# Folding the attention weights by split parts, with the bias as a row, and another order of the first chunk

### Which function is being tuned?

```python
x = x + 0.5 * ffn(layernorm(x))
x = x + attention(layernorm(x))
x = x + 0.5 * ffn(layernorm(x))

# ffn: weights = softmax of the two largest router scores, 0 for the other experts
hidden = silu(einsum('bsd,efd->bsef', x, w_gate)) * einsum('bsd,efd->bsef', x, w_up)
out = einsum('bsef,edf,bse->bsd', hidden, w_down, weights)

# attention: 16 query heads over 4 key and value groups, each of size 128
Q, K, V = x @ WQ.T + bQ, x @ WK.T + bK, x @ WV.T + bV     # K and V repeated 4 times
scores = einsum('btd,bsd->bts', Q, K)                      # summed over all heads, causal mask
Z = einsum('bts,bsd->btd', softmax(scores) / sqrt(128), V)
out = Z @ proj
```

### What was edited?

Fold: the weights `wk`, `wv`, `wq`, `proj` and the biases `bv`, `bq` are split into high parts (ScalarE, in the last chunk) and low parts (GpSimd, behind its last token weights), and each fold product is three matmuls on the parts. The score bias is one row product instead of 24 products of one column; VectorE turns the row into a column by a mask and a sum. The six additions over the repeats, and those of `bq`, move from behind GpSimd's loop into its steps 3 to 6, which run during chunks 1 to 4. `raw_dn` shares its memory with `wq` and `proj`, whose load waits for it. First chunk: gate 0 comes ahead of the router scores, the third block (gate 2, up 2) ahead of the token weights of the chunk, gate 3 and up 3 ahead of the next chunk's scores; ScalarE and VectorE follow that order.

```diff
 # SyncE
-                    for n in ("wq", "wk", "wv", "proj", "bq", "bk", "bv"):
+                    for n in ("wk", "wv", "bq", "bk", "bv", "wq", "proj"):
+                        if n == "wq":
+                            sp.wait_ge(wlow, DN_READY)
...
 # GpSimd
+                for c in range(2, CHUNKS):
+                    prep.rstd_of(pool, c)
+                    prep.token_weights(pool, c - 1, wb_made)
+                    if c == 3:
+                        pool.wait_ge(att_in, 16 * 9)
+                        nc.gpsimd.tensor_copy(fold.aw["wk"][:, :, D], load["attn"]["bk"][0]).then_inc(wk_ready, 1)
+                        nc.gpsimd.memset(fold.aw["wk"][:, :, D + 1], 0.0).then_inc(wk_ready, 1)
+                        add_head_group(0, 0)
+                    elif c == 4:
+                        add_head_group(0, 1)
+                        add_head_group(0, 2)
+                    elif c == 5:
+                        add_head_group(1, 0)
+                        add_biases()
+                    elif c == 6:
+                        add_head_group(1, 1)
+                        add_head_group(1, 2)
             prep.token_weights(pool, CHUNKS - 1, wb_made)
...
+                for n in ("proj", "wv", "bv", "bq", "wk", "wq"):
+                    fold.part_low(pool, n)
...
 # ScalarE, chunk()
+                if last and fold is not None:
+                    fold.part_high(act, "wv", [(att_in, 16 * 9), (up_made, FB * (CHUNKS - 1))])
+                    fold.part_high(act, "bv", [])
+                    fold.part_high(act, "bq", [(bq_folded, R - 1)])
+                    fold.part_high(act, "wk", [(wk_ready, 2), (dn_made, CT * (CHUNKS - 1))])
+                    fold.part_high(act, "wq", [(folded, R - 1)])
                 silu(c, 2)
...
 # VectorE, chunk()
+                if opened:
+                    gate_up(c, 2)
+                    weigh(c, 2)
                 if not (isinstance(c, int) and c + 2 >= CHUNKS):
                     prep.statistics(dve, c + 2)
-                gate_up(c, 2)
-                weigh(c, 2)
+                if not opened:
+                    gate_up(c, 2)
+                    weigh(c, 2)
...
 # TensorE, first chunk
-                pe.wait_ge(wlow, GATE_READY)
+                product(gate_ps[0], slice(0, P), 0, {
+                    0: [(whigh, GATE_READY), (prep.xt_hi_done, KD)], KD: [(prep.xt_lo_done, KD)],
+                    2 * KD: [(wlow, GATE_READY)]}).then_inc(gate_made, 1)
                 prep.logits(pe, 0, 0, misc_ps)
-                gate(0, 0, 0)
+                product(up_ps[0], slice(F, F + P), 0, {0: [(whigh, UP_READY)],
+                                                       2 * KD: [(wlow, UP_READY)]}).then_inc(up_made, 1)
                 prep.logits_by_token(pe, 0, misc_ps)
-                pe.wait_ge(wlow, UP_READY)
-                up(0, 0, 0)
                 gate(0, 0, 1)
                 pe.wait_ge(prep.xn_done, 2)
                 prep.transpose(1, 0, early_ps)
                 up(0, 0, 1)
+                gate(0, 0, 2)
+                up(0, 0, 2)
                 weight(0, 0)
-            chunk(0, 0, True, False)
+                pe.wait_ge(prep.gap_done, 1)
+                prep.transpose(1, 1, misc_ps)
+                gate(0, 0, 3)
+                up(0, 0, 3)
+                prep.logits(pe, 1, 1, misc_ps)
+                gate(0, 0, 4)
+                prep.logits_by_token(pe, 1, misc_ps)
+                up(0, 0, 4)
+                hidden(0, 0, 5)
...
 # Fold
+    def part_high(self, act, n, arrived):
+        for summed_or_loaded in arrived:
+            act.wait_ge(*summed_or_loaded)
+        hi = self.parts[n][0]
+        self.nc.scalar.activation(hi[:, :, :], self.raw(n), ACT.Copy).then_inc(self.part_hi[n], 1)
+
+    def part_low(self, pool, n):
+        hi, lo = self.parts[n]
+        pool.wait_ge(self.part_hi[n], 1)
+        self.nc.gpsimd.tensor_tensor(lo[:, :, :], self.raw(n), as_f32(hi[:, :, :]), ALU.subtract).then_inc(self.part_lo[n], 1)
...
+        def pairs(a, b, stationary):
+            return [(stationary(x, g), y[:, g, :]) for g in gs for x, y in split_terms(*self.parts[a], *self.parts[b])]
...
-        for m, d in enumerate(blocks):
-            group(ybias_ps[:, m:m + 1], [(wk[:, g, d], bq[:, 0, g:g + 1]) for g in gs])
-        group(cbias_ps, [(bq[:, 0, g:g + 1].broadcast_to([P, P]), wk[:, g, D:D + 1]) for g in gs])
+        group(row_ps, pairs("bq", "wk", lambda x, g: x[:, g, :].broadcast_to([P, P]))).then_inc(self.row_made, 1)
...
-            last = group(a_ps[m], [(wq[:, g, d], wk[:, g, :]) for g in gs])
+            last = group(a_ps[m], pairs("wq", "wk", lambda x, g: x[:, g, d]))
...
-        group(vbias_ps, [(bv[:, g:g + 1].broadcast_to([P, P]), proj[:, g, :]) for g in gs])
+        group(vbias_ps, pairs("bv", "proj", lambda x, g: x[:, g, :].broadcast_to([P, P])))
...
-            last = group(b_ps[m], [(wv[:, g, d], proj[:, g, :]) for g in gs])
+            last = group(b_ps[m], pairs("wv", "proj", lambda x, g: x[:, g, d]))
```

More of the change, by code:

```diff
@@ L294, in moe_phase @@
             raw_gu = sb("raw_gu", [P, KD, 2 * F])
-            raw_dn = sb("raw_dn", [P, FB, D])
+            raw_dn = fold.aw["raw_dn"]
+            fold.parts_in((h_hi, h_lo), (xt_hi, xt_lo))
             raw_rt = sb("raw_rt", [P, KD, E])
@@ L301, in moe_phase @@
             whigh, wlow = sem("whigh"), sem("wlow")
-            att_in, folded, rep_in = sem("att_in"), sem("folded"), [sem("wq_rep_in"), sem("proj_rep_in")]
+            att_in, folded, bq_folded, wk_ready, rep_in = sem("att_in"), sem("folded"), sem("bq_folded"), sem("wk_ready"), [sem("wq_rep_in"), sem("proj_rep_in")]
             repeats = [raw_gu[:, :, :].rearrange("p k n -> p (k n)")[:, r * NG * D:(r + 1) * NG * D] for r in range(R - 1)]
@@ L353, in _, with add_head_group @@
                 prep.token_weights(pool, 0, None)
-            with pool.Fori(2, CHUNKS) as c:
-                prep.rstd_of(pool, c)
-                prep.token_weights(pool, c - 1, wb_made)
+            def add_head_group(i, r):
+                total = load["attn"][("wq", "proj")[i]][0]
+                flat = total.rearrange("p g d -> p (g d)")
+                n = i * (R - 1) + r
+                pool.wait_ge(rep_in[i], 16 * (R - 1))
+                need(pool, folded, n)
+                nc.gpsimd.tensor_tensor(flat, flat, repeats[r], ALU.add).then_inc(folded, 1)
@@ new lines, in add_biases @@
+            def add_biases():
+                bq = load["attn"]["bq"][0]
+                for r in range(1, R):
+                    need(pool, bq_folded, r - 1)
+                    nc.gpsimd.tensor_tensor(bq[:, 0, :], bq[:, 0, :], bq[:, r, :], ALU.add).then_inc(bq_folded, 1)
+            if load is None:
+                with pool.Fori(2, CHUNKS) as c:
+                    prep.rstd_of(pool, c)
+                    prep.token_weights(pool, c - 1, wb_made)
+            else:
+                for c in range(2, CHUNKS):
+                    prep.rstd_of(pool, c)
+                    prep.token_weights(pool, c - 1, wb_made)
+                    if c == 3:
[12 more added lines that the diff above has]
+                        add_head_group(1, 2)
@@ L403, in chunk @@
             def chunk(c, par, last, first=False):
[L404 to L412, removed]
+                silu(c, 0)
+                if first:
+                    prep.xt_high(act, c + 1, 1 - par, 0, misc_ps)
+                silu(c, 1)
+                hi(c, par, 0)
+                if first:
+                    prep.xt_high(act, c + 1, 1 - par, 1, misc_ps)
+                hi(c, par, 1)
                 if not last and not first:
@@ L435, in _ @@
                     weight_high(n)
+                silu(0, 0)
                 prep.logits_out(act, 0, misc_ps)
-                silu(0, 0)
                 prep.pair_weights(act, 0)
@@ L440, in _ @@
                 prep.xt_high(act, 1, 1, 0, early_ps)
+                silu(0, 2)
                 hi(0, 0, 0)
@@ L443, in _ @@
                 hi(0, 0, 1)
+                silu(0, 3)
                 weight_high(UP_READY)
-            chunk(0, 0, False, first=True)
+                prep.logits_out(act, 1, misc_ps)
+                hi(0, 0, 2)
+                hi(0, 0, 3)
+                silu(0, 4)
+                prep.pair_weights(act, 1)
+                hi(0, 0, 4)
+                silu(0, 5)
+                hi(0, 0, 5)
+            else:
+                chunk(0, 0, False, first=True)
             with act.Fori(0, (CHUNKS - 2) // 2) as j:
@@ L448, in _ @@
                 chunk(2 * j + 2, 0, False)
+            if fold is not None:
+                fold.part_high(act, "proj", [(folded, 2 * (R - 1))])
             chunk(CHUNKS - 1, 1, True)
@@ L553, in _ @@
                 after.normalise(dve, 0)
-                fold.dve(dve)
+                fold.dve(dve, ident)
             else:
@@ L562, in _, with product @@
         def _(pe):
-            def product(out, block_of, par):
```

(87 more changed lines are left out.)

### Where does the old version spend its time?

One profiled execution on the slowest core, in us unless ns is written; L12 is line 12 of the kernel. 1 busy time (PEld: TensorE's weight loads), 2 busy tenths in 40 slices (PEclk: granted clock), 3 DMA queues, 4 the chain that ended last, 5 costly groups with the idle time before them and its releaser, 6 DMA issues. The chain is left out here.

```text
span 675.0 us, 11436 instructions
## 1 busy us (share of the span) xinstructions
PE 648.6 (96%) x4032; PEld 560.8 (83%) x4032; DVE 453.3 (67%) x1294; ACT 238.6 (35%) x513; POOL 111.1 (16%) x187
## 2 busy tenths in 40 slices
PE   3999999999998997999999999989999999999998
PEld 2778978889787897899998997877888878888787
DVE  5786766766657446877777768757675666756553
ACT  3433242332423223444444444433233332333321
POOL 2111010110105403312223212101010110101100
PEclk9999999999999999999999999999999999999999
DMA  7470000000002000000000000000000000000001
GB/s 240 155 222 2 1 0 0 0 0 0 0 0 72 24 1 0 2 1 1 1 1 1 1 1 1 1 1 1 32 1 32 0 31 31 0 32 0 32 1 64
DMA packets 16456, 16.67 MB, mean 25 GB/s; under 512 B 1696, under 2 KB 15904, under 8 KB 16416
## 3 DMA queue, kind: packets, MB, share of 16 engines
q1 hardware_dynamic: 14640, 13.78, 6.4%
q10 hardware_dynamic: 1776, 2.38, 1.0%
HBM read 11.96 MB, written 4.19 MB: 24 GB/s over the span
## 5 line engine op out<-in xcount | busy, mean ns | idle before, releaser
L466 DVE TENSOR_TENSOR moe_gu<-moe_sg,s 128x512 f32<-128x512 f32 x96 | 65.7, 685 | 89.8 <-PE s L566 50.7
L566 PE MATMUL s<-xt_hi,gu_hi 128*128 128x512 f32 x384 | 124.7, 406 | 0.8 <-PEq L776 0.8
L566 PE MATMUL s<-xt_lo,gu_hi 128*128 128x512 f32 x384 | 121.0, 396 | 0.0
L566 PE MATMUL s<-xt_hi,gu_lo 128*128 128x512 f32 x384 | 120.9, 396 | 0.0
L401 ACT ACTIVATE moe_h_hi<-moe_hid 128x512 fp32r<-128x512 f32 x96 | 60.7, 632 | 159.7 <-DVE moe_hid L472 158.8
L590 PE MATMUL q<-dn_hi,moe_h_hi 128*128 128x256 f32 x384 | 109.6, 285 | 1.4 <-DVE moe_h_lo L477 1.2
L590 PE MATMUL q<-dn_hi,moe_h_lo 128*128 128x256 f32 x384 | 107.3, 279 | 0.0
L590 PE MATMUL q<-dn_lo,moe_h_hi 128*128 128x256 f32 x384 | 107.1, 279 | 0.0
L566 PEld LDWEIGHTS s<-xt_lo,gu_hi 128*128 128x128 f32 x384 | 72.3, 188 | 17.7
L566 PEld LDWEIGHTS s<-xt_hi,gu_lo 128*128 128x128 f32 x384 | 72.3, 188 | 17.7
L566 PEld LDWEIGHTS s<-xt_hi,gu_hi 128*128 128x128 f32 x384 | 68.9, 189 | 16.5 <-issue 1.3
(11 more groups left out here) (140 smaller groups left out, 1068.4 us busy)
## 6 DMA issues: line engine op xcount, KB each, us to landing
x<-in_x SPq DMA_DIRECT2D x8, 512.0 KB, 3.6
out<-x SPq DMA_DIRECT2D x7, 512.0 KB, 2.9
moe_raw_gu<-in_wq SPq DMA_DIRECT2D x3, 512.0 KB, 7.6
moe_raw_gu<-in_proj SPq DMA_DIRECT2D x3, 512.0 KB, 5.0
moe_raw_gu<-in_w_gate ACTq DMA_DIRECT2D x2, 384.0 KB, 4.9
moe_raw_gu<-in_w_up ACTq DMA_DIRECT2D x2, 384.0 KB, 6.3
moe_raw_dn<-in_w_down ACTq DMA_DIRECT2D x1, 768.0 KB, 9.3
wq<-in_wq SPq DMA_DIRECT2D x1, 512.0 KB, 3.9
```

The source lines that it names most:

```text
L466: nc.vector.tensor_tensor(gu[:, fb % 2, :], sg[:, fb % 2, :], up_ps[fb % 2], ALU.mult).then_inc(gu_done, 1)
L566: last = nc.tensor.matmul(out, w[a][:, k, block_of], b[:, par, k, :], start=i == 0, stop=i == len(terms) - 1)
```

### What were the times without the change?

| | before |
|---|---|
| time, median of 3 (range) | 678.63 us (677.39 to 681.45) |
| the profiled execution: time | 676.83 us |
| its span in the trace | 675.0 us |
| TensorE matmul busy | 648.6 us, 96% |
| VectorE busy | 453.3 us, 67% |
| ScalarE busy | 238.6 us, 35% |
| GpSimd busy | 111.1 us, 16% |
| granted TensorE clock | 1.00 over the span |

### What happened to the run time?

New time over old: 1.0041, so close to no change.

The changed kernel took 679.92 us (median of 14 executions, 677.43 to 681.56) against 677.37 us (14 executions, 676.10 to 681.65) of the kernel before on the same chip: a ratio of 1.0041, 95% interval 1.0027 to 1.0056. By that ratio, which is not the ratio of the two medians, it is 2.8 us slower; the medians differ by 2.55 us. 676.3 us had been forecast, counted from 678.6 us, so a gain of 2.3 us.

A forecast was written before the change was run, and what follows sets the result against it. TensorE, busy for 96% of the span, was taken to bound the kernel. 678.6 - 2.7 (fold) + 0.4 (additions) = 676.3 us, between 673.0 and 679.2; within 1% given 0.93.

The forecast's parts named there:

- the first chunk: Gate 0 starts 0.85 us earlier, but VectorE ends the chunk and TensorE already waits 1.4 us there; no gain expected.
- the fold: On TensorE, 11.3 us becomes 8.4 us with 72 split matmuls; VectorE's normalised tile at 243.26 us limits the gain to 2.7 us.
- the trade of the additions: Six GpSimd additions move from chunks 6 and 7 into chunks 1 to 4: new waits against saved ones, about +0.4 us.
- The price of a chunk: TensorE's wait in each of chunks 1 to 4 from the moved additions: about 0.6 us each, 2.4 us together.
- The saving: Old TensorE waits blamed on the additions: 1.2 us before the down matmuls, at most 1.1 us in two shorter waits.
- the two shorter waits: TensorE's waits for the weighted hidden block, blamed on the additions where they ran before; at most 1.1 us to save.
- The wait of 1.2 us ahead of the down products: TensorE's wait before the down matmuls, blamed on additions stretching VectorE's low-part subtraction where they ran before; 1.2 us counted as saved.
- the weight splits: Splitting the fold's weights in the last chunk was said to fall in time that ScalarE and GpSimd have.
- the idle 1.18 us of VectorE: VectorE's idle time in the first chunk, said to absorb the later first weighted block, behind the third gate and up.

### Why was the prediction wrong?

The main cause of the measured 2.8 us is the place of the six GpSimd additions over the repeats of WQ and proj: they cost 3 to 3.8 us where they now run. In chunks 1 to 4 each first addition lies over VectorE's low-part subtraction at the end of the chunk, which goes from 0.68 to about 1.5 us; TensorE then waits 0.6 to 0.8 us for the last weighted block, and each of these chunks takes 28.9 to 29.1 us in place of 28.1 us. With the additions cut to one column (which leaves the sums incomplete) the four waits went, and the kernel took 676.16 in place of 679.92 us (ratios to the kernel before of 0.9985 and 1.0041); with the first chunk in its old order as well, 674.60 in place of 677.67 us. So the additions cost more than the fold gives. The new order of the first chunk adds 2.0 us, through the clock. With either of the two alone taken away, no loss clear of noise is left (0.9985, interval 0.9962 to 1.0009, and 1.0011, interval 0.9992 to 1.0029).

The step that failed is the trade of the additions. The forecast gave each of the four chunks 0.6 us of waiting, 2.4 us together, and counted at most 2.3 us of old waits as saved, so that the trade came to about +0.4 us (with all 2.3 us saved its terms give +0.1). In the traces it came to +3.0 us, 3.65 us lost and 0.6 us saved.
- The price of a chunk was too low. The stall was foreseen, and the four waits were nearly of the size forecast: 0.78, 0.67, 0.59 and 0.67 us, 2.7 us together. But TensorE reached the next chunk 1.03, 0.85, 0.87 and 0.90 us later, 3.65 us in all. With the old first chunk, the four chunks take 3.2 us longer in the trace with the additions than in the one without; the rest, about 0.1 us for each chunk, stays without them, and its cause is open.
- The saving was too high: only 0.6 us went, at the end of chunk 6. The other of the two shorter waits, 0.49 us, had never been the additions' doing: it stands at 472.17 us, in the second expert phase. The wait of 1.2 us ahead of the down products came back in full, because the low part of `proj` on GpSimd now lies over the subtraction ahead of them in chunk 7 (1.90 us, against 0.69 us for the next one, under which GpSimd is idle); this is read from the trace, no run moved that split alone. The forecast had said that the weight splits fall in time that GpSimd has. GpSimd had it; VectorE, whose subtraction it held, had not.

The second failure is the first chunk. The forecast put it at nothing, since VectorE ends that chunk. For the end of the chunk the trace bears this out: TensorE's first product began 0.60 us earlier (0.85 us forecast), the idle 1.18 us of VectorE absorbed the later first weighted block, and chunk 1 began 0.2 us later. The prediction stopped there. TensorE came to the boundary earlier and stood 3.07 in place of 1.41 us, and the forecast had no term for the clock, which the profile before showed at 1.00 throughout. With the old order put back the kernel went from 1.0041 to 1.0011 times the kernel before, 2.0 us, and 10 of 12 executions had the full mean clock, against 1 of 14. The new order alone, on the kernel before, cost 0.43%, 2.9 us.

Its price is the clock. At full clock the order costs nothing: with the additions cut, executions with a mean clock of 1.000 took 674.17 us with the new order and 674.36 us with the old. In the trace of the new order alone the clock falls in that wait (at 41.0 us), and with the wait filled with matmuls it does not; but in the profiled execution of the full change it held there, behind 3.07 us. Filling the wait in the full change does not bring the time back (679.73 us): the clock then falls behind a 2.14 us wait at the start of the attention. There the moment seems to matter: pushing that wait back by matmuls ahead of the fold, with the old first chunk, took the executions with full clock from 10 of 12 to 5 and 2, though on another chip. It is not the moment counted from the start, since the wait ended at 258.04 us in a trace in which the clock fell and at 258.14 us in one in which it held; in all three traces with a fall there it came 242.3 us behind the speed-up of the first chunk's matmuls. What decides whether a wait of this length lets the clock fall is not shown, and how the 2.0 us of the order divide among these places is open.

The fold went as forecast: 2.57 us shorter in the trace against 2.7 us, held at its end by the normalised tile, as said (0.20 us of waiting). With the old first chunk and additions of one column, which leaves the fold's gain and the 0.6 us at the end of chunk 6, the kernel is 2.2 us faster than before (0.9967, interval 0.9949 to 0.9984), 1.6 us by the medians. So some of the 3.2 us that the trace shows in these two places is lost again elsewhere, part of it in the slower chunks.

The sum: -2.2 for the fold and the saving at the end of chunk 6, +3.0 for the additions (1.0011 against 0.9967), +2.0 for the order of the first chunk, +2.8 us. The forecast had -2.3 us for the whole.

### What carries over to other kernels?

An addition on GpSimd is not free because GpSimd is idle: look at which VectorE instruction with all operands in SBUF runs at the same time, and whether that instruction ends a stage. Here the first addition under such an instruction cost 0.9 us and a second one, behind it, nothing more, since no such instruction started under it.

When work is moved ahead on the engine that bounds the kernel but another engine ends the stage, the time is not won, it is gathered into one longer wait; and behind a longer wait TensorE may run at half its clock. Compare the mean clocks of many executions, not only the traces: a median can move by 2 us where the profiled schedule is the same.

### What did the runs show of the hardware that was not expected?

- One addition of GpSimd in a chunk (1.03 and 0.87 us lost) cost as much as two (0.85 and 0.90 us): only the one that ran when VectorE's subtraction started held it, and a VectorE instruction with an operand in PSUM kept its 0.67 us.
- TensorE's granted clock fell to 0.50 behind waits of 3.09 us (to 47.8 us, in the kernel before with the new first chunk) and of 2.14 us (to 262 us, changed kernel), while waits of 3.07 us in the changed kernel and of the same 2.14 us in the kernel before left it at 1.00. Executions of one kernel differ by this: with the additions cut to one column, 674.17, 676.25 and 678.46 us at mean clocks of 1.000, 0.997 and 0.992.
- The falls keep a fixed distance from the speed-up of the first matmuls: 242.3 us in three traces in which the speed-up lay at 15.6, 16.3 and 17.9 us, and 23.9 us in two others (17.1 and 18.1 us). The times of the speed-up are estimates from the distances of the matmuls' starts.
- The clock fell once with no long wait ahead of it: from 239.1 to 242.5 us, in the kernel before with the new first chunk and its wait filled. The 24 one-column products of the old fold, during which TensorE counts as busy, had begun at 235.31 us.
- TensorE's first matmuls of 512 columns take 0.43 us each, and later ones 0.23 us (the column of the granted clock shows 1.00 from the start). The step came anywhere from 15.6 to about 18.4 us, and with the old first chunk the token weights of chunk 1 began at 40.22 us after an early rise and at 41.1 to 41.2 us otherwise. The Trainium skill, "TensorE: Matmul & The Clock Gate", section "What's actually happening", says that the point at which matmuls become fast varies by 500 ns either way. The traces agree that it varies, but their spread is nearly 3 us, and the measurement decides.
